# Maxima split and gates clipped by max and sum over a short axis

## The diff under test

The negative maxima are written by `max1` straight into the tile that is transposed, which is now there twice, one for each parity of the sequence. In `negative_max` a reduction by maximum over an axis of one element, negated and rounded, gives the high half with its sign turned, and a sum over an axis of two gives the low half. The selectors, which TensorE multiplies with the transposed rows, take minus the first of these rows and plus the second, so they are made by two reductions and a subtraction. In `expert_gates` the clip at zero is a maximum over an axis of two, whose second row is a tile of zeros, and the guard against a sum of zero takes the sum as scalar operand of one instruction with one tile.

```diff
@@ -159,8 +159,7 @@
         PR = sb("PR", [2, P])
         qr = sb("qr", [2, D])
         QN = sb("QN", [QBUF, 2, REP * P], F32R)
-        NM = sb("NM", [2, TILES, 2, REP])
-        NMHL = sb("NMHL", [TILES, 4, 2 * REP])
+        NMHL = sb("NMHL", [2, TILES, 4, 2 * REP])
         MX = sb("MX", [REP * P], F32R)
         ON = sb("ON", [REP * P], at=where["MX"])
         PT = sb("PT", [G, REP * P])
@@ -177,8 +176,8 @@
         shift = sb("shift", [LAYERS, B, 1])
         smx = sb("smx", [B, 4])
         gt = sb("gt", [B, E], at=where["ang"])
-        gd = sb("gd", [B, 8])
-        gw = sb("gw", [B, E], at=where["turns"])
+        gd = sb("gd", [B, 8], at=where["turns"])
+        gw = sb("gw", [2, E])
         assert top[0] <= nc.sbuf_usable_end, (top[0], nc.sbuf_usable_end)
 
         h3_late = sb("h3_late", [H3LATE, 2, KC, P], F32R, at=where["w0_s"])
@@ -340,6 +339,7 @@
             pool.memset(half_neg[:], -0.5).then_inc(on["tables_made"], 1)
             pool.memset(eps_t[:], EPS).then_inc(on["tables_made"], 1)
             pool.memset(V1[:], 1.0).then_inc(on["v1_ready"], 1)
+            pool.memset(gw[:, 1], 0.0).then_inc(on["gw_zeroed"], 1)
             pool.memset(NMHL[:], 0.0).then_inc(on["nm_zeroed"], 1)
 
             def bias_by_gate(layer):
@@ -958,8 +958,6 @@
                     on["mask_made"], 1)
                 dve.tensor_reduce(mask_b[:], ident[:].rearrange("p (k b r) -> p b k r", k=SUB, b=HALF), AX.XY,
                                   ALU.add).then_inc(on["mask_made"], 1)
-                dve.tensor_reduce(mask_s[:], ident[:].rearrange("p (a g r) -> p g a r", g=2, r=REP), AX.XY, ALU.add).then_inc(
-                    on["mask_made"], 1)
                 dve.tensor_reduce(mask_h[:], ident[:].rearrange("p (a r) -> p r a", r=REP), AX.X, ALU.add).then_inc(
                     on["mask_made"], 1)
                 dve.wait_ge(on["mask_made"], 2)
@@ -967,8 +965,13 @@
 
             def max_selectors():
 
-                dve.wait_ge(on["mask_made"], 5)
-                dve.tensor_copy(SEL[:], mask_s[:].unsqueeze(2).to_broadcast([P, 2, P])).then_inc(on["sel_made"], 1)
+
+                dve.wait_ge(on["ident_made"], 1)
+                part = ident[:].rearrange("p (j i g r) -> p i g j r", i=4, g=2, r=REP)
+                then(dve.tensor_reduce(mask_s[:, 0], part[:, 1], AX.XY, ALU.add))
+                then(dve.tensor_reduce(mask_s[:, 1], part[:, 2], AX.XY, ALU.add))
+                then(dve.tensor_tensor(mask_s[:, 1], mask_s[:, 1], mask_s[:, 0], ALU.subtract))
+                dve.tensor_copy(SEL[:], mask_s[:, 1].unsqueeze(2).to_broadcast([P, 2, P])).then_inc(on["sel_made"], 1)
 
             def gate_select():
                 dve.wait_ge(on["table_in"], 16)
@@ -1104,20 +1107,21 @@
             def max1(s, n):
                 m, gp = n // TILES, n % TILES
                 dve.wait_ge(*filled_at(f"S1_{s}_{n}"))
-                dve.tensor_reduce(NM[:, s % 2, gp, :, 2 * m:2 * m + 2].rearrange("p g r -> p r g"),
+                if s >= 2:
+                    dve.wait_ge(*filled_at(f"MT_{s - 2}"))
+                elif not n:
+                    dve.wait_ge(on["nm_zeroed"], 1)
+                dve.tensor_reduce(NMHL[:, s % 2, gp, 0].rearrange("p (g r) -> p r g", g=2)[:, 2 * m:2 * m + 2],
                                   bank_of(f"S1_{s}_{n}")[:].rearrange("p (r g t) -> p r g t", r=2, g=2), AX.X, ALU.max,
                                   negate=True).then_inc(on["max1_done"], 1)
 
             def negative_max(s):
 
                 dve.wait_ge(on["max1_done"], G * (s + 1))
-                if s:
-                    dve.wait_ge(*filled_at(f"MT_{s - 1}"))
-                else:
-                    dve.wait_ge(on["nm_zeroed"], 1)
-                nm = NM[:, s % 2].rearrange("p j g r -> p j (g r)")
-                then(dve.tensor_copy(NMHL[:, :, 0].bitcast(F32R), nm))
-                dve.tensor_tensor(NMHL[:, :, 1], nm, NMHL[:, :, 0], ALU.subtract).then_inc(on["nm_lo"], 1)
+                nm = NMHL[:, s % 2]
+                then(dve.tensor_reduce(nm[:, :, 1].bitcast(F32R), nm[:, :, 0].unsqueeze(3), AX.X, ALU.max, negate=True))
+                dve.tensor_reduce(nm[:, :, 2], nm[:, :, 0:2].rearrange("p j i w -> p j w i"), AX.X, ALU.add).then_inc(
+                    on["nm_lo"], 1)
 
             def max_rows(s):
 
@@ -1156,15 +1160,15 @@
 
             def expert_gates(s):
 
-                d, w = gd[:, s], gw[:, s]
+                d, v, w = gd[:, s], gw[:, 0], gt[:, s]
                 dve.wait_ge(on["gate_exp"], 2 * (s + 1))
                 then(dve.tensor_scalar(d[:, 2:3], d[:, 2:3], 8.0, 8.0, ALU.mult, ALU.add))
                 then(dve.reciprocal(d[:, 3:5], d[:, 1:3]))
-                then(dve.tensor_scalar(w, gt[:, s], d[:, 3:4], d[:, 4:5], ALU.mult, ALU.subtract))
-                then(dve.tensor_scalar(w, w, 0.0, None, ALU.max))
+                then(dve.tensor_scalar(v, gt[:, s], d[:, 3:4], d[:, 4:5], ALU.mult, ALU.subtract))
+                dve.wait_ge(on["gw_zeroed"], 1)
+                then(dve.tensor_reduce(w, gw[:].rearrange("p i e -> p e i"), AX.X, ALU.max))
                 then(dve.tensor_reduce(d[:, 5:6], w, AX.X, ALU.add))
-                then(dve.scalar_tensor_tensor(out=d[:, 6:7], in0=d[:, 5:6], scalar=0.0, in1=d[:, 5:6],
-                                                 op0=ALU.is_equal, op1=ALU.add))
+                then(dve.tensor_scalar(d[:, 6:7], d[:, 5:6], 0.0, d[:, 5:6], ALU.is_equal, ALU.add))
                 then(dve.reciprocal(d[:, 7:8], d[:, 6:7]))
                 h = hgs[:, s % 2, 0:ER].rearrange("p (e r) -> p e r", e=E)
                 dve.scalar_tensor_tensor(out=h, in0=h, scalar=d[:, 7:8], in1=w.unsqueeze(2).to_broadcast([P, E, R1]),
@@ -1592,7 +1596,7 @@
 
             def max_on_rows(s):
                 pe.wait_ge(on["nm_lo"], s + 1)
-                transposes(f"MT_{s}", [NMHL[:].rearrange("p j i w -> p (j i w)")])
+                transposes(f"MT_{s}", [NMHL[:, s % 2].rearrange("p j i w -> p (j i w)")])
 
             def scores_less_max(s, g2):
 
```

More of the change, by code:

```diff
@@ L82 @@
 ident_made tables_made mask_made rope_args trig_done sin_signed gates_done gbias_made pool_step
-gsel_made aeff_hi aeff_lo beff_hi beff_lo w0_sum w0_hi w0_lo w0_lo_dve wq_hi wq_lo wo_hi wo_lo
+gsel_made gw_zeroed aeff_hi aeff_lo beff_hi beff_lo w0_sum w0_hi w0_lo w0_lo_dve wq_hi wq_lo wo_hi wo_lo
 wb_hi wb_lo hf_ready mb_hi mb_lo v1_ready nm_zeroed sel_made xt0_ready max0_ready exp0_done p0_ready xb_ready
@@ L116, in build @@
         mask_k = sb("mask_k", [2])
-        mask_s = sb("mask_s", [2])
+        mask_s = sb("mask_s", [2, 2])
         mask_h = sb("mask_h", [REP])
@@ L623, in key_blocks @@
                 act.wait_ge(*filled_at(f"KT_{s}"))
-                act.wait_ge(on["mask_made"], 6)
+                act.wait_ge(on["mask_made"], 5)
                 if s >= 2:
```

## The computation

```python
# second attention: 32 query heads of 16, 8 key heads, 128 keys
scores = jnp.einsum('bhqd,bhkd->bhqk', q, k) * scale
probs = jax.nn.softmax(scores, axis=-1)
ctx = jnp.einsum('bhqk,bhkd->bhqd', probs, v)
...
# gates of the last part, 8 experts per token
gate_logits = jax.nn.softmax(xf @ W_gate.T, axis=-1)
thresholds = jax.nn.sigmoid(xf @ W_thr.T + b_thr) * MAX_THRESHOLD
adapted = gate_logits - thresholds
selected = (adapted >= 0).astype(x.dtype)
weights = adapted * selected
wsum = jnp.sum(weights, axis=-1, keepdims=True)
wsum = jnp.where(wsum == 0, jnp.ones_like(wsum), wsum)
weights = weights / wsum
```

## Baseline

| | before |
|---|---|
| time, median of 3 runs | 244.86 us (243.05 to 246.51) |
| time of the profiled execution | 244.22 us |
| its span in the profile | 242.4 us |
| TensorE (PE) busy | 230.5 us, 95% |
| VectorE (DVE) busy | 187.3 us, 77% |
| ScalarE (ACT) busy | 128.1 us, 53% |
| GpSimd (POOL) busy | 132.8 us, 55% |
| chain that ended last | PE 72%, DVE 17%, DMA 5%, issue 4% |

### Its profile

How to read it: one execution, slowest core, us unless ns; L and a number is a source line. 1 busy time by engine, 2 the same in 40 slices (tenths; PEclk the granted TensorE clock), 3 DMA queues, 4 the chain that set the end, 5 groups by cost and what they waited for, 6 DMA issues and landing times.

```text
span 242.4 us, 5085 instructions
## 1 busy us (share of the span) xinstructions
PE 230.5 (95%) x1726; PEld 170.5 (70%) x1726; DVE 187.3 (77%) x459; ACT 128.1 (53%) x281; POOL 132.8 (55%) x212
## 2 busy tenths in 40 slices
PE   7999889999998999999999999999999999999992
PEld 7886577986876566758758656757668757668871
DVE  6479878628889959598789799987799989775363
ACT  2878879633552732454384555733724464732520
POOL 5237999897897734605847726443725034416520
PEclk9999999999999999999999999999999999999998
DMA  7999995001000000000000000000000200002102
GB/s 206 396 419 376 327 403 191 29 15 46 0 0 4 0 3 0 0 4 0 4 0 0 4 0 3 0 3 1 0 3 0 91 3 13 30 0 87 47 0 87
DMA packets 6649, 16.93 MB, mean 70 GB/s; under 512 B 993, under 2 KB 993, under 8 KB 5857
## 3 DMA queue, kind: packets, MB, share of 16 engines
q1 hardware_dynamic: 6336, 16.60, 18.6%
q10 hardware_dynamic: 288, 0.01, 0.1%
HBM read 14.51 MB, written 2.10 MB: 69 GB/s over the span
## 4 chain that ended last, share of the span: by engine, by line
PE 72%; DVE 17%; DMA 5%; issue 4%; SPq 1%; ACT 0%; DVEq 0%; ACTq 0%
PE bank L1477 37%; PE bank L1468 7%; PE bank L1617 5%; PE bank L1587 5%; PE bank L1604 5%; DVE NM L1107 5%; PE bank L1538 4%; PE bank L1631 2%; DMA X<-in_x 2%; PE bank L1525 2%; DMA wkv<-in_wkv 2%; PE bank L1531 2%; DVE H L1006 1%; PE bank L1609 1%; PE bank L1493 1%
## 5 line engine op out<-in xcount | busy, mean ns | idle before, releaser
L1107 DVE TENSOR_REDUCE NM<-bank 128x4 f32<-128x512 f32 x64 | 40.2, 681 | 5.1 <-PE bank L1587 4.9
L673 ACT ACTIVATE PT<-bank 128x512 f32<-128x512 f32 x64 | 33.6, 602 | 18.4 <-PE bank L1609 18.4
L605 ACT ACTIVATE XN<-X,shift,rstd 128x512 f32<-128x512 f32 x32 | 25.8, 815 | 12.4 <-POOL shift L392 10.4
L1061 DVE SCALAR_TENSOR_TENSOR X<-bank,small,X 128x512 f32<-128x512 f32 x24 | 17.9, 744 | 12.5 <-PE bank L1477 12.5
L403 POOL TENSOR_TENSOR X<-X,gbias 128x512 f32<-128x512 f32 x16 | 21.5, 1345 | 10.1 <-ACT XN L605 10.1
L1040 DVE BATCH_NORM_STATS2 stats<-X 128x6 f32<-128x512 f32 x32 | 22.0, 688 | 3.9 <-DMA X<-in_x 3.4
L1477 PE MATMUL bank<-w_s,H 128*128 128x512 f32 x96 | 24.6, 404 | 0.0
L1477 PE MATMUL bank<-wo_s,HC 128*128 128x512 f32 x96 | 24.5, 403 | 0.0
L1477 PE MATMUL bank<-wq_s,H 128*128 128x512 f32 x96 | 24.1, 400 | 0.0
L390 POOL TENSOR_TENSOR ve<-mv,eps_t 128x1 f32<-128x1 f32 x32 | 6.1, 191 | 30.3 <-DVE mv L1042 30.2
L352 POOL TENSOR_TENSOR HC<-UT,HC 128x512 fp32r<-128x512 f32 x8 | 10.3, 1281 | 22.0 <-ACT HC L541 22.0
(11 more groups left out here) (143 smaller groups left out, 479.9 us busy)
## 6 DMA issues: line engine op xcount, KB each, us to landing
X<-in_x SPq DMA_DIRECT2D x8, 256.0 KB, 8.0
ct<-in_ctx_t SPq DMA_DIRECT2D x8, 256.0 KB, 6.4
C<-in_ctx SPq DMA_DIRECT2D x8, 256.0 KB, 5.6
out<-X SPq DMA_DIRECT2D x8, 256.0 KB, 2.0
PT<-in_lora_a SPq DMA_DIRECT2D x1, 1024.0 KB, 8.0
w_raw<-in_w SPq DMA_DIRECT2D x1, 1024.0 KB, 10.3
PT<-in_lora_b SPq DMA_DIRECT2D x1, 1024.0 KB, 12.4
wq_raw<-in_wq SPq DMA_DIRECT2D x1, 1024.0 KB, 14.4
```

Of the source, the lines that this page charges most:

```text
L605: act.activation(XN[:, n % XNBUF], X[:, s], ACT.Identity, bias=shift[:, layer, s], scale=rstd[:, layer, s]).then_inc(xn_ready[layer], 1)
L673: act.activation(PT[:, 2 * (n % TILES) + n // TILES], bank_of(f"S2_{s}_{n}")[:], ACT.Exp).then_inc(on["exp1_done"], 1)
L1061: dve.scalar_tensor_tensor(out=X[:, s], in0=y, scalar=scale, in1=X[:, s], op0=ALU.mult, op1=ALU.add).then_inc(resid_done[layer], 1)
L1107: dve.tensor_reduce(NM[:, s % 2, gp, :, 2 * m:2 * m + 2].rearrange("p g r -> p r g"), bank_of(f"S1_{s}_{n}")[:].rearrange("p (r g t) -> p ...
```

## Forecast, written ahead of the run

The prediction took TensorE, busy for 95% of the span, as the bound, VectorE mattering only where TensorE waits. Gains of 0.55, 0.5 and 0.65 us sum to about 1.7 us, giving 243.2 us, range 240.8 to 245.6.

## Measured

Run time went down by 1.0%.

| | before | after |
|---|---|---|
| time, median of 14 runs each | 245.19 us (243.05 to 247.87) | 242.52 us (241.91 to 244.28) |
| ratio to before, 95% interval | | 0.9897 (0.9872 to 0.9921) |
| time of the profiled execution | 244.22 us | 242.61 us |
| its span in the profile | 242.4 us | 240.8 us |
| VectorE busy | 187.3 us | 180.4 us |

The kernel became faster by 1.0%, about 2.5 us (1.9 to 3.1 us, from the interval). The ratio and its interval are those of the fast runs, and not the quotient of the two medians.

The account below looks back on a forecast made before the run.

Parts of the forecast that it names:

- The reductions: Replacements for the old cast, subtraction and clip on VectorE: forecast not to be held up, costing about 0.2 us each.
- the difference of the maxima at 94 us: First of three counted chain pieces: of 1.1 us, some 0.55 us is TensorE idle time, query products running until 95.0.
- the cast at 131 us: Middle of the three counted chain pieces, 1.22 us long against 0.2 us for a reduction: half taken, 0.5 us gain.
- the clip at 231 us: Last counted chain piece, in the gates: about 0.65 us gain, as the next multiplication meets the GpSimd sum ending at 232.21.
- The sum of 1.7 us: Total forecast gain from the three counted chain pieces: 0.55, 0.5 and 0.65 us.
- The new selectors: Additional steps at the start, about half a microsecond of VectorE, claimed to run while TensorE waits for loads.
- The way to the other side: Freed VectorE time shifts the order; later two-tile operations meet GpSimd, held a microsecond each on the chain: about 246 us.

## Looking back

### Why the prediction was right

The kernel was forecast to gain about 1.7 us, to 243.2 us in a range of 240.8 to 245.6; it gained about 2.5 us (ratio 0.9897, interval 0.9872 to 0.9921) and takes 242.52 us. The main cause is the one that was forecast: VectorE's copies, single-tile clips and two-tile sums over SBUF stood still while GpSimd ran an instruction over two tiles, and the reductions that replace them don't. At the four places that were worth something, the old instructions took 1.14 to 1.32 us in place of 0.17 to 0.19 and ended 0.03 to 0.06 us behind a GpSimd instruction. With the old instructions put back into the new buffers, waits and selectors, the gain was gone (ratio to before 0.9983, interval 0.995 to 1.0015). With GpSimd's subtractions cut from 512 to 4 columns in the kernel before, the same old instructions fell from 1.1 to 1.3 us to 0.17 to 0.23 us where such a subtraction had run, and stayed at 1.23 us where another GpSimd sum still ran.

The Trainium skill, in "SBUF — State Buffer", section "SBUF: two separate sides", says that VectorE and GpSimd share one pair of ports, that a VectorE instruction in a two-port mode or with two SBUF inputs takes it whole, and that whoever comes second is blocked to the end. The traces agree: the clip that started at 231.10 us, 0.19 us into a GpSimd subtraction, ended at 232.24, and the subtraction at 232.21. In "VectorE: DVE Perf Modes", section "The perf-mode tier table", the Trainium skill lists the reduction with the one-element-per-cycle mode only. The traces agree with that too: of the 24 reductions that replaced the old forms, 12 ran while GpSimd had an instruction under way, and the longest took 224 ns.

Point by point:

- The reductions were taken at about 0.2 us each, held up by nothing. They take 175, 221 and 172 ns (medians), with no long one among them. The forecast rested on thin ground here: of the eight old reductions of 0.16 us from which it was read, only those at 172.87 and 209.87 us ran beside a GpSimd instruction, and the one next to the long clip, at 232.28 us, started 0.07 us after the GpSimd instruction had ended.
- For the difference of the maxima at 94 us, 0.55 us was forecast, with TensorE's products until 95.0 us as the bound. Between two fixed pieces of the chain around this place the kernel gained 0.74 us. The term was too small: from the end of the query products to the next scores TensorE took 0.87 us before and takes 0.04 us after. Beside the idle time of 0.56 us, the transposition of the maxima, 0.33 us long and behind the wait before, now falls under the end of the products.
- For the cast at 131 us, half of the excess, 0.5 us, was forecast: 0.51 us measured in the same way. The half was taken without a reason, so that it came out is luck.
- For the clip at 231 us, 0.65 us was forecast, limited by the next multiplication's being held: 0.54 us measured. The multiplication became longer by only 0.06 us. The bound was TensorE's own products, which ran until the transposition, 0.43 us after the multiplication had ended; the number came near for another reason than the one given.
- The sum of 1.7 us left one place out, and this is the step that missed: the first sequence's maxima, at 74.90 us, worth 0.61 us. The three places that it counted gave 1.79 us together. The old difference took 1.23 us there, beside a bias sum of GpSimd, but the chain of waits has it as a piece of 0.04 us with 1.11 us of "issue" behind it.
- The new selectors were to cost nothing at the start, which holds as far as it can be seen: kernels that have them reach the same early piece of TensorE's work 26.20 to 26.24 us behind the landing of the load of x that stands in the chain, the kernel before 26.59 us.
- The way to the other side, holds that move to later two-tile instructions on the chain, was not seen on the chain of the kernel after. It did occur, off the chain, in the kernel before with GpSimd's subtractions cut short: the multiplication of the gates at 209 us took 1.21 us in place of 0.35.

The piece that was overlooked, in the chain of the kernel before (start us, us, what):

```profile
74.90 0.04 DVE NMHL L1120
74.94 1.11 issue
76.05 0.28 DVE smx L1066
```

and in its timeline, with GpSimd's instruction:

```profile
74.90 1.23 DVE L1120 TENSOR_TENSOR NMHL<-NM,NMHL 128x32 f32<-128x32 f32 x1
...
74.79 1.29 POOL L403 TENSOR_TENSOR X<-X,gbias 128x512 f32<-128x512 f32 x1
```

The same place in the timeline of the kernel after:

```profile
75.76 0.22 DVE L1123 TENSOR_REDUCE NMHL<-NMHL 128x32 f32<-128x64 f32 x1
...
75.72 1.29 POOL L403 TENSOR_TENSOR X<-X,gbias 128x512 f32<-128x512 f32 x1
```

The "issue" right behind the start of the difference was here its own held time, so such a piece asks for a look at the duration of the instruction ahead of it. The holds showed in the maximum of the group, not in its median; ten were removed, and of these four were worth something, since TensorE waited behind them. The others, such as the clips at 171 and 208 us, were VectorE's own time: it is busy for 6.9 us less, and the kernel is faster by 2.5.

### What to carry to other kernels

Where a short VectorE instruction has a median of 0.2 us and a maximum over 1 us, look at what GpSimd runs beside the long ones; if their ends coincide, a form that isn't held (here a reduction over an axis of one or two elements) takes the hold away at little cost in length: 172 ns against 172 for the clip, 221 against 194 for the sum. Count the gain only where TensorE waits behind the held instruction, place by place, and look under the chain's "issue" pieces too. A removed hold can come back in the next instruction over two tiles. And look at what is left: in the kernel after, two held instructions still stand in the chain, the scaling of the first attention's probabilities at 77.94 us (1.14 us, its shortest 0.34) and a product of two SBUF tiles at 146.66 us (1.73 us, its shortest 0.69), both beside GpSimd. What these are worth no run here shows.

### What had not been expected of the hardware

The guard in its new form, a TENSOR_SCALAR of one element per partition with a scalar operand from SBUF, isn't held either: beside GpSimd's rotation of the queries at 171.2 us it took the same 0.21 us as everywhere (213 to 215 ns in eight), while the old clip, a TENSOR_SCALAR of eight elements, was held to 1.14 us at the same step. The guard's old form with two tiles of one element took 0.57 and 0.99 us in place of 0.16 in two of eight cases. The Trainium skill, in "Vector Engine (DVE) Microarchitecture Reference", section "Performance modes — why throughput varies by op and dtype", asks, for the two-port mode, that the outermost dimension that is not one be even, or odd with matching sizes. The traces agree, if one element counts as neither. In the kernel before, the one-element TENSOR_SCALAR with two constants that opens the gates took 0.15 us at 170.98 us, in the midst of GpSimd's rotation of the queries (170.13 to 171.42 us). Two TENSOR_SCALARs of more elements were held, one with a constant (the clip, eight elements) and one with scalar operands from SBUF (the scaling of the first attention's probabilities, 128 elements, 1.14 us at 77.63 us), so by these cases it is the single element, and not the scalar operand, that the free ones share.

The hold seems to go both ways: at 129.51 us in the kernel before, VectorE's multiplication of two SBUF tiles (0.69 us) started 0.05 us ahead of GpSimd's bias sum, and the sum took 1.80 us; fourteen of the sixteen bias sums took 1.27 to 1.30. After, at 129.10 us, the same pair took 0.69 and 1.80 us again. The other long sum, 1.74 us at 148.71 us in the kernel before, started under the same multiplication of another sequence, which had itself been held behind a GpSimd subtraction and took 1.73 us.
